# Four attention blocks on one Trainium2 chip: the work between attention layers by tiles of 128 tokens, 32-row picks, planned unused products, offsets for the order of jobs

### What does this kernel compute?

```
x: (4, 512, 128), context: (4, 154, 128), all f32
L0:  x += causal_attention(ln(x)) over 512 own keys + 154 context keys     # 16 heads of 8
     x += gelu(ln(ln(x)) @ w1 + b1) @ w2 + b2
L1:  x += self_attention(ln(x)) @ Wo1 + bo1          # 16 heads of 8, 512 keys
     x += cross_attention(ln(x), context) @ Wo2 + bo2  # 16 heads of 8, 154 keys
     lin, g = split(ln(x) @ Wff1 + bff1);  x += (lin * g * sigmoid(1.702 g)) @ Wff2 + bff2
L2:  x = ln(ln(one_head_attention(x, x) + x) + x)    # one head of 128
     x = ln(ln(one_head_attention(x, context) + x) + x)
     x = ln(gelu(gelu(x @ f0 + b) @ f1 + b) + x)
L3:  x = one_head_attention(x, context) + x
```

### What was edited?

1. The jobs between attention layers (`att`, `stats`, `hat`, `turn`, `bias`, `hid`, `ffn`, `wo`, `lin`, `gate`, `kd`, `vd`) and of the one-head blocks (`qd`, `own`, `Sd`, `pt`, `pv`, `h1`, `h2`, `store`) are of one tile of 128 tokens. The projections to queries, keys and values stay jobs of 256 tokens. `hid`, `lin`, `Sd` and `pt` take rotating banks in place of paired ones. The second product of the gate is one DVE instruction for the four chunks of a tile.
2. Selection matrices are of 32 rows, and products with them run on 32 rows of TensorE; they are built on DVE in place of POOL and ACT. The queries of the cross attention's second half are picked too. The cast of three picked operands goes from DVE to ACT.
3. The numbers of unused products come from the planner, which puts them where it foresees a gap of over 0.8 us before a job that claims a bank.
4. Each group of jobs has an offset of its own in the order (`AHEAD`, some 170 entries). The planner now counts a load of an activation table, and some constants changed.
5. The last weight sets are asked for only after the first sets, the mask and the first broadcasts have landed.

```diff
-PICKED = (("q", 0, 0), ("k", 0, 0), ("kc", 0), ("k", 1, 1))
+PICKED = (("q", 0, 0), ("k", 0, 0), ("kc", 0), ("k", 1, 1), ("q", 2, 1))
+CAST_BY_ACT = (("q", 0, 0), ("k", 0, 0), ("kc", 0))
-SLACK = 0.15
+SLACK = 0.13
+TABLE_LOAD = 1.28
+FILLER = 0.22
+FILLED_SHARE = 0.8
+TABLE_STAY = 1048.6
-STAY = 2.0
+STAY = 1.2
+AHEAD = {
+    ("PV", 0, 0): -8, ("PV", 1, 0): -17, ("PV", 1, 1): -5, ("S", 0, 0): -4, ("S", 1, 0): -6, ("S", 1, 1): -31,
...
-    rank = {(j, i): r + FIRST_HALF_AHEAD * first_half_chain(j) for (j, i), r in rank.items()}
+    rank = {(j, i): r + AHEAD.get(group_of(j), 0.0) for (j, i), r in rank.items()}
...
-    def norm(k, hf, src, affine):
-        add(("stats", k, hf), None, [dve(P, 2), dve(10, 2), ("DVE", 0.3), ("POOL", 0.71 + SEM_HOP)], [src])
-        add(("hat", k, hf), None, [dve_sb(P, 4 if affine else 2), ("DVE", SEM_HOP if affine else 0.0)], [("stats", k, hf)])
+    def norm(k, t, src, affine=True):
+        add(("stats", k, t), None, [("DVE", 0.74), ("POOL", 0.56 + SEM_HOP)], [src])
+        add(("hat", k, t), None, [dve_sb(P, 2 if affine else 1), ("DVE", SEM_HOP)], [("stats", k, t)])
...
-        add(("hid", hf), "AB", [mm(HT, 4), act(HT, 4, 1)], [("turn", 2, hf)])
-        add(("ffn", 0, hf), "R", [mm(D, 8), dve(HT)], [("hid", hf), ("bias", "b2", hf)])
+            add(("hid", t), "R", [mm(P, 4), act(P, 4, 1)], [("turn", 2, t)])
+            add(("ffn", 0, t), "R", [mm(D, 4), dve(P)], [("hid", t), ("bias", "b2", t)])
...
+        if e == "PE" and unit:
+            gap = start - max(clock[e], free[unit])
+            if gap > 0.8:
+                fillers[j] = int(FILLED_SHARE * (gap - 0.2) / FILLER)
...
+            r = slice(KB * g, KB * g + KB)
             for i in range(2):
                 for term in range(3):
-                    mm = pe.matmul(ps[:, i * n:(i + 1) * n], picks[0 if key[0] == "q" else 1][:, term, 2 * g + i, :],
-                                   parts[:, o, term, 0:n], start=(term == 0), stop=(term == 2))
+                    mm = pe.matmul(ps[:, i * n:(i + 1) * n], picks[r, 0 if key[0] == "q" else 1, term, i, :],
+                                   parts[r, o, term, 0:n], start=(term == 0), stop=(term == 2),
+                                   tile_position=(KB * g, 0))
...
-        KEPT_BUSY = {("turn", 8, 0): 11, ("turn", 9, 0): 11, ("turn", 10, 0): 8, ("pv", "m"): 1, ("pt", "c"): 2,
-                     ("pv", "c"): 1, ("Sd", "c"): 1, ("pt", "d"): 2, ("pv", "d"): 1, ("Sd", "d"): 1, ("qd", "c"): 1,
-                     ("qd", "d"): 1, ("h1",): 1, ("h2",): 1}
-        BUSY_BETWEEN_LAYERS = {("turn", 2, 1): 22, ("ffn", 0, 1): 3}
+        def pe_keep_busy(pe, job):
+            ps = claim(pe, job)[:, 0:4 * P].rearrange("p (a t) -> p a t", t=P)
+            for _ in range(FILLERS[job]):
+                pe.matmul(ps, identb[:, :], identb[:, :].unsqueeze(1).to_broadcast([P, 4, P]), start=True, stop=True)
...
             if what == "later":
+                for there in (w_loaded[0], w_loaded[1], mask_loaded, bc_loaded[0]):
+                    sp.wait_ge(there, 16)
                 load_weights(sp, 2)
...
-                await_taken(sp, ("pv", "d"))
-                sp.dma_start(out.rearrange("(t p) d -> p t d", p=P), to[:, :, :]).then_inc(stored, 16)
+                t = job[1]
+                await_taken(sp, ("pv", "d", t))
+                sp.dma_start(out[t * P:(t + 1) * P, :], to[:, t, :]).then_inc(stored, 16)
```

More of the change, by code:

```diff
@@ L189, in dve_sb @@
     def dve_sb(n, count=1):
-        return ("DVE", count * (0.13 + n / 960))
+        return ("DVE", count * (0.19 + n / 960))
     def pool(n, count=1):
@@ L228, in plan @@
     add(("mask",), None, [dve(P)], [("load", "mask")])
[L229 to L232, removed]
+    add(("v_ones",), None, [("DVE", 1.8)], [("hat", 0, TPH - 1)])
+    add(("sels",), None, [("DVE", 2.0)], [])
+    for key, time, after in ((("k", CAUSAL, 1), 0.9, ("sel", "kc", 0, 0)), (("k", SELF, 0), 0.9, ("nm", 0)), (("kc", 1), 0.6, ("nm", 0))):
@@ L233, in plan @@
         add(("ones", *key), None, [("POOL", time)], [after])
-    for i in range(1, 3 * HALVES):
-        add(("qzero", i), None, [("POOL", 1.8)], [("nm", i - 1) if i > 1 else None])
-    add(("col",), "R", [mm(P, 1, False), act(36), pool(4, 4)], [("load", "rows")])
+    for i in range(1, 3 * HALVES - 1):
+        add(("qzero", i), None, [("POOL", 1.8)], [("nm", i - 1) if i > 1 else ("sel", "kc", 0, 0)])
+    add(("col",), "R", [mm(P, 1, False), act(36), act(1), pool(4, 4)], [("load", "rows")])
@@ L237, in plan @@
     for hf in range(HALVES):
-        n = norm(0, hf, ("load", f"x{hf}"), False)
-        add(("turn", 0, hf), "R" if hf else "ACC", [mm(P, 1.05), act(HT)], [n, ("col",)])
+        for t in tiles_of(hf):
+            n = norm(0, t, ("load", f"x{hf}"), False)
+            if hf:
+                jobs[("stats", 0, t)][2].append(("hat", 0, TPH - 1))
+                jobs[n][2].append(("sel", "k", CAUSAL, 0, 0))
+            add(("turn", 0, t), "R", [mm(P, 0.55), act(P, 1, 2)], [n, ("col",)])
+        turned = [("turn", 0, t) for t in tiles_of(hf)]
@@ L259, in plan @@
[L259 to L276, removed]
@@ L284, in plan @@
-        add(("kd", hf), "R", [mm(HT), act(HT)], [("turn", 7, hf)])
-        add(("vd", hf), "R", [mm(P, 2), dve(HT)], [("turn", 7, hf), ("kd", hf)])
+        outs = [[("out", GROUPS * (HALVES * a + hf) + g) for g in range(GROUPS)] for a in range(3)]
+        for t in tiles_of(hf):
+            add(("att", t), None, [dve(P)], outs[CAUSAL])
+            norm(1, t, ("att", t))
+            norm(2, t, ("hat", 1, t), False)
+            add(("bias", "b2", t), None, [pool(P)], [("hat", 2, t)])
+            add(("turn", 2, t), "R", [mm(P, 0.55), act(P, 1, 2)], [("hat", 2, t)])
+            add(("hid", t), "R", [mm(P, 4), act(P, 4, 1)], [("turn", 2, t)])
+            add(("ffn", 0, t), "R", [mm(D, 4), dve(P)], [("hid", t), ("bias", "b2", t)])
+            add(("bias", "bo1", t), None, [pool(P)], [("ffn", 0, t)])
+            norm(3, t, ("ffn", 0, t), False)
+            add(("turn", 3, t), "R", [mm(P, 0.55), act(P, 1, 2)], [("hat", 3, t)])
@@ new lines, in plan @@
+        turned = [("turn", 3, t) for t in tiles_of(hf)]
+        split(("k", SELF, hf), HT, turned)
+        split(("q", SELF, hf), HT, turned)
+        add(("v", SELF, hf), "R", [mm(P, 2), dve(HT)], turned)
+        for t in tiles_of(hf):
+            add(("turn", 11, t), "R", [mm(P, 0.55), act(P)], outs[SELF])
+            add(("wo", SELF, t), "R", [mm(D), dve(P)], [("turn", 11, t), ("bias", "bo1", t)])
+            add(("bias", "bo2", t), None, [pool(P)], [("wo", SELF, t)])
+            norm(4, t, ("wo", SELF, t), False)
+            add(("turn", 4, t), "R", [mm(P, 0.55), act(P, 1, 2)], [("hat", 4, t)])
@@ new lines, in plan @@
+        split(("q", CROSS, hf), HT, [("turn", 4, t) for t in tiles_of(hf)])
+        for t in tiles_of(hf):
+            add(("turn", 12, t), "R", [mm(P, 0.55), act(P)], outs[CROSS])
+            add(("wo", CROSS, t), "R", [mm(D), dve(P)], [("turn", 12, t), ("bias", "bo2", t)])
+            add(("bias", "bff2", t), None, [pool(P)], [("wo", CROSS, t)])
+            norm(5, t, ("wo", CROSS, t), False)
+            add(("turn", 5, t), "R", [mm(P, 0.55), act(P, 1, 2)], [("hat", 5, t)])
+            add(("lin", t), "R", [mm(P, 4), act(P, 4, 1)], [("turn", 5, t)])
+            add(("gate", t), "AB", [mm(P, 4), act(P, 2, 1), act(P, 2, 1), dve(P, 4), dve_sb(FC * P), ("DVE", SEM_HOP)],
+                [("turn", 5, t), ("lin", t)])
+            add(("ffn", 1, t), "R", [mm(D, 4), dve(P)], [("gate", t), ("bias", "bff2", t)])
+            add(("turn", 7, t), "R", [mm(P, 0.55), act(P)], [("ffn", 1, t)])
+            add(("kd", t), "R", [mm(P), act(P)], [("turn", 7, t)])
+            add(("vd", t), "R", [mm(P), dve(P)], [("turn", 7, t), ("kd", t)])
@@ L289, in plan @@
         add(("vx", a), "R", [mm(D, 2), dve(D, 2)], [("kx", a)])
[L290 to L294, removed]
+    last = {}
+    for t in range(OT):
+        add(("qd", "m", t), "R", [mm(P), act(P)], [("turn", 7, i) for i in tiles_of(t)])
+        add(("own", t), "R", [mm(P, 0.55), dve(P)], [("kd", i) for i in tiles_of(t)] + [("qd", "m", t)])
+        add(("bias", "m", t), None, [pool(P)], [("own", t)])
@@ L313, in plan @@
[L313 to L319, removed]
+        for t in range(OT):
+            keys = {"m": [(what, i) for what in ("kd", "vd") for i in range(NT)] + [("own", t)], "c": [("kx", "c"), ("vx", "c")],
+                    "d": [("kx", "d"), ("vx", "d")]}[a]
+            if a != "m":
+                add(("qd", a, t), "R", [mm(P), act(P)], [last[t]])
+            add(("Sd", a, t), "R", [mm(n), dve(n), act(n, 1, 1), ("ACT", 0.1)], [("qd", a, t)] + keys)
+            add(("pt", a, t), "R", [mm(P, 5 if a == "m" else 2.5, False), act(512 if a == "m" else 256)], [("Sd", a, t)])
+            add(("pv", a, t), "R", [mm(D, 4 if a == "m" else 2), dve_sb(P), ("DVE", 0.1 + SEM_HOP)], [("pt", a, t)])
+            if a == "d":
```

(125 more changed lines are left out.)

548 lines of the change are left out of this document (224 added, 324 removed), and 12 rows, old and new, of the table AHEAD.

### What does the profiler show before the change?

The page is one execution under the profiler, slowest core; times in us unless marked ns, Lnnn a source line. Parts: engine busy times, 40 slices in busy tenths (PEclk is TensorE's granted clock), DMA queues, the critical chain, the costliest instruction groups (busy, mean ns, idle before and its releaser), DMA issues.

```text
span 300.6 us, 6193 instructions; the slowest of 8 cores (298.6 to 300.6 us)
## 1 busy us (share of the span) xinstructions
PE 248.6 (83%) x2203; PEld 139.7 (46%) x2203; DVE 173.9 (58%) x492; ACT 168.7 (56%) x289; POOL 52.2 (17%) x123
## 2 busy tenths in 40 slices
PE   0788999999967987697999999987788876859575
PEld 0456675455444534463444444443243565625133
DVE  5578676979922463868688773275362455352431
ACT  5643766566788616034777778868458543403222
POOL 8304233301110111101011020023021200020100
PEclk9999999999999997867999999999979999986879
DMA  6930052110000060012000001201200000000000
GB/s 150 319 120 2 28 152 43 26 34 2 3 0 2 21 181 11 0 52 55 0 3 2 0 2 30 77 2 53 55 0 2 1 2 0 0 0 2 0 0 17
DMA packets 14242, 10.91 MB, mean 36 GB/s; under 512 B 2381, under 2 KB 13831, under 8 KB 14087
## 3 DMA queue, kind: packets, MB, share of 16 engines
q1 hardware_dynamic: 13591, 9.99, 11.9%
q10 hardware_dynamic: 624, 0.54, 0.7%
HBM read 7.41 MB, written 3.12 MB: 35 GB/s over the span
## 4 chain that ended last, share of the span: by engine, by line
PE 59%; DVE 14%; ACT 13%; issue 9%; POOL 2%; ACTq 1%; POOLq 0%; DVEq 0%
PE psum L865 10%; PE psum L835 9%; PE psum L797 6%; DVE mx L1372 5%; PE psum L765 3%; PE psum L877 3%; ACT E L1185 2%; PE psum L895 2%; PE psum L1020 2%; PE psum L733 2%; ACT q_stack L1173 2%; PE psum L861 2%; PE psum L814 2%; PE psum L718 2%; DVE st L1319 2%
## 5 line engine op out<-in xcount | busy, mean ns | idle before, releaser
L1372 DVE TENSOR_REDUCE mx<-psum 128x2 f32<-128x308 f32 (+5 forms) x176 | 94.1, 583 | 24.8 <-PE psum L793 10.0
L1185 ACT ACTIVATE E<-psum 128x1024 f32<-128x1024 f32 (+1 forms) x72 | 70.3, 977 | 32.4 <-PE psum L835 21.0
L1173 ACT COPY q_stack<-psum 2x512 bf16<-2x512 bf16 x48 | 27.5, 572 | 17.7 <-PE psum L814 16.9
L835 PE MATMUL psum<-q_stack,k_stack 114*128 114x256 bf16 (+1 forms) x224 | 35.7, 270 | 0.7 <-ACT hid L1203 0.7
L865 PE MATMUL psum<-E,v_self 128*9 128x256 f32 (+1 forms) x448 | 33.1, 366 | 0.9 <-ACT acc_s L1193 0.6
L797 PE MATMUL psum<-k_stack,q_stack 114*128 114x512 bf16 (+3 forms) x96 | 28.2, 328 | 1.6 <-ACT q_stack L1163 0.3
L1623 POOL TENSOR_SCALAR nm<-mx 128x8 bf16<-128x8 f32 x24 | 5.8, 243 | 128.1 <-DVE mx L1372 78.0
L835 PEld LDWEIGHTS psum<-q_stack,k_stack 114*128 114x128 bf16 x224 | 20.9, 99 | 9.0 <-issue 3.7
L1484 DVE RECIPROCAL rden<-psum 128x8 f32<-128x8 f32 x24 | 4.9, 205 | 27.2 <-PE psum L1020 27.1
L977 PE MATMUL psum<-identb 128*128 128x512 bf16 x68 | 20.3, 427 | 0.0
L1611 POOL TENSOR_TENSOR rs<-ve,nhalf 128x2 f32<-128x2 f32 x17 | 12.1, 712 | 45.3 <-DVE ve L1326 45.3
(11 more groups left out here) (183 smaller groups left out, 428.1 us busy)
## 6 DMA issues: line engine op xcount, KB each, us to landing
q_stack<-q_scratch SPq DMA_DIRECT2D x10, 192.0 KB, 3.3
wset<-in_weights SPq DMA_DIRECT2D x1, 1664.0 KB, 15.1
bc<-in_bc SPq DMA_DIRECT2D x1, 960.0 KB, 11.3
q_scratch<-parts SPq DMA_DIRECT2D x5, 192.0 KB, 2.1
wset<-in_weights SPq DMA_DIRECT2D x1, 832.0 KB, 9.1
k_stack<-k_scratch SPq DMA_DIRECT2D x4, 192.0 KB, 4.1
q_scratch<-parts SPq DMA_DIRECT2D x5, 128.0 KB, 1.9
k_scratch<-parts SPq DMA_DIRECT2D x2, 192.0 KB, 3.0
```

Source lines behind the costliest of these rows:

```text
L835: mm = pe.matmul(ps[:, j * HT:j * HT + HT - q0], k, q, start=True, stop=not masked)
L1173: i = act.copy(q_stack[r:r + NEG, HALVES * a + hf, 4 * g + r // TILE_ROWS:4 * g + 4:2, :], ps.bitcast(BF16)[r:r + NEG, 0:2 * HT].rearrange ...
L1185: r = act.activation(e[:, :, 0:m], ps.rearrange("p (j t) -> p j t", j=4)[:, :, 0:m], ACT.Exp)
L1372: dve.tensor_reduce(o, src, AX.X, ALU.max).then_inc(frees(job), 1)
```

### What were the times without the change?

| | before |
|---|---|
| time, median of 3 runs | 305.85 us (304.89 to 325.55) |
| profiled execution, its own time | 302.48 us |
| its span, slowest core | 300.6 us (cores 298.6 to 300.6) |
| PE busy | 248.6 us (83%), 2203 matmuls |
| DVE busy | 173.9 us (58%), 492 instructions |
| ACT busy | 168.7 us (56%), 289 instructions |
| POOL busy | 52.2 us (17%), 123 instructions |
| mean granted TensorE clock, slowest core | 0.947 of full |
| chain that ended last | PE 59%, DVE 14%, ACT 13%, issue 9% |

### Did it help?

Faster: a run takes 4.1% less time than it did.

The changed kernel takes 292.9 us (median of 4 runs, 292.62 to 293.09) against 305.52 us of the kernel before; the ratio is 0.9593, with a 95% interval of 0.9571 to 0.9615. Each ratio is against runs of the kernel before made beside that kernel, so that a ratio and a plain difference of two times can differ by about 1 us. The profiled execution itself took 292.62 us, with a span of 290.8 us on its slowest core.

A forecast was written before the change was run, and what follows sets the result against it. The prediction took TensorE to bound the attention rounds, and one half's chain standing alone to bound the stretches between layers and the one-head blocks. Savings of 5 + 4 + 3 + 2 + 1 - 1 = 14 us gave 292 us, range 282 to 302.

The forecast's parts named there:

- 5 us from shorter norms between the layers: Between the attention layers, about 85 to 140 us: some seven norms on the chain, each about 0.7 us shorter, 5 us saved.
- 4 from norms: One-head blocks, from about 258 us: two norms with the division save 1.7 us, about 4 us over three such passes.
- 3 from other paired steps in the one-head blocks: One-head blocks: paired scores, exponentials, transposes and values give about 3 us more.
- 2 from the clock: Where TensorE waited and the clock was 0.77 and 0.66: planned products and fewer waits may give back 2 us.
- 1 at the start: Start of the kernel: the smaller setup of the picks gives 1 us.
- less 1 of costs: Whole kernel: doubled instruction counts, the added picks' copies and products ahead of real work cost about 1 us.
- Norms in half the time: Each norm of 2.52 us: about 1.4 us is paired DVE work, a single tile needs half, so about 0.7 us goes.
- the way to a slower kernel: Offsets and unused products misfit the chip: 4 us lost in each of three layers, 2 us in the tail; 306 us.
- The attention rounds: Attention rounds: TensorE is full, 19.80 of 20 us at the full clock, so the change removes almost nothing there.

### Why the time was forecast well and its cause was not

The forecast was 292 us and the kernel takes 292.9. That they agree is luck. The sum that led there, 5 us from shorter norms between the layers, 4 from norms and 3 from other paired steps in the one-head blocks, 2 from the clock, 1 at the start, less 1 of costs, is wrong in most of its terms.

**The main cause.** Two parts of the change carry the gain. The offsets for the order give 2.6%, about 8 us: with the old rule for the order (4.0 added for the first half's chain) in place of the offsets, the changed kernel took 0.9852 of the time before, with them 0.9593. The pick in place of a round trip through DRAM for the last queries gives 1.8%, about 5 us: with it undone alone the ratio was 0.9775. With both undone it was 1.0044, so that tiles, smaller picks and planned unused products by themselves win nothing in the time of the slowest core, and 1.3 us in that of the median core (298.9 against 300.2 us). That the order matters by itself was shown on the kernel before as well: offsets of its own, on jobs of 256 tokens, brought it to 0.9848.

The parts are not independent, though. The offsets gave 1.5% on jobs of 256 tokens and 2.6% on tiles. With the offsets in place the tiles do give something: with TensorE made to wait for both tiles in the one-head blocks the kernel took 0.9690, 1.0% more. The kernel before with the pick and offsets of its own was not run. If the two added up there too it would stand at about 0.967, an estimate from the ratios 0.9848, 0.9593 and 0.9775, each known to about 0.5%; what the tiles add on top would then be about 1% or less. The later weight loads were not undone alone either.

**Norms in half the time: the step that failed.** The prediction took 1.4 us of a norm's 2.52 us as paired work and halved it, for about seven norms on the chain. But the mark `x2`, for two instructions, in the rows it read meant that the kernel before already issued one instruction for each tile. Jobs of one tile issue the same instructions; only two small ones, the addition of epsilon on VectorE and the power on GpSimd, are cut in two. The last tile still leaves after all of them: 2.52 us from statistics to statistics as before. The pass of two norms with the division took 5.71 us for both tiles; now the first tile is through after 5.49 us and the second after 6.18 us, where 1.7 us less was forecast. Between the end of the first layer's last round of attention and the end of the next layer's first round, where 5 us were to be saved, the time was 43.0 us before. In the changed kernel with the old rule it was 42.2 us with the last queries through DRAM and 44.5 us with their pick; only with the offsets did it take 39.1 us, and the kernel before with offsets of its own took 40.8 us. Cutting an instruction saves little: the addition of epsilon took 169 ns (median) for 2 elements and takes 154 ns for 1, twice as often. The Trainium skill, in "VectorE: DVE Perf Modes", section "The TRN2 errata — SBUF-src ops pay a fixed extra latency per instruction", says that a large tile pays a fixed latency once and many small tiles pay it once each; this trace agrees, as the 154 ns for one element show. DVE's busy time rose from 173.9 to 185.8 us.

**The one-head blocks.** Here the tiles give something, as the first goes ahead to TensorE and ScalarE while DVE is on the second. The last stretch, from the end of the last round of attention, fell from 65.6 to 61.0 us; with TensorE made to wait for both tiles it took 64.7 us, and the whole kernel 295.68 us in place of 292.9. The forecast had 4 + 3 us and a part of the clock's 2 us there; it got 4.6 in all.

**In the attention part, the new kernel without offsets and pick loses.** With the old rule and the last queries through DRAM, the last round of attention ended at 238.9 us against 233.9 before the change. The loss lies behind the second layer's first round, which ended at 148.8 us against 149.6. The 5 us lost eat the 5.7 us won behind (59.9 against 65.6 us), a loss which the prediction had only as the way to a slower kernel. It was read in one execution, which took 308.17 us where the median is 305.69, so a part of it is that execution's. Which of tiles, casts and planned products makes it was not tried.

**The order and the pick had no gain in the sum.** The offsets entered only as the way to a slower kernel, with 12 us lost in attention, and the pick's copies as part of a cost of 1 us. Signs of both stood in the trace of the kernel before. From 100 to 150 us, 17.3% of the chain that ends last, 8.7 us, are maxima of the scores, 3.1 us of it among norms, projections and splits; after the change they are 6.4%. That it is the place of the maxima through which the offsets work is argued from these shares and not shown. The queries' way through DRAM showed in the table of DMA issues, 2.1 us there and 3.3 us back. The clock adds to its price: with the round trip TensorE was busy for 3.06 us of 5 and then ran at 0.54 and 0.50 of its clock over 10 us, where it had 1.00 and 0.66 with the pick. The Trainium skill, in "TensorE: Matmul & The Clock Gate", section "What's actually happening", has the clock follow how busy the engine has been; here the trace agrees, with the lower clock behind the window of 3.06 us.

**The clock.** The unused products were worth 1.0% against having none (0.9692 against 0.9593), 2 to 3 us, all of it behind the last round of attention, where 2 us were forecast. This is not what the change brought, as the kernel before had 68 of its own; what those were worth was not measured.

**The start.** 1 us was forecast from the smaller setup. By medians over the cores, the first maximum of the scores came at 18.9 us with the old rule for the order, against 20.8 before the change, but at 22.2 us with the offsets. The first round of attention ended at 41.7 us after the change and at 41.0 before it, and at 45.7 us with the old rule. So nothing was won here.

**The attention rounds** were called full, with almost nothing to remove. They were full, and yet the first eight ended 4.7 us earlier (101.9 against 106.6 us): with the old rule for the order they ended at 106.7, so it was the offsets that moved them. An engine at 9 tenths can be busy with what isn't needed next.

### What carries over to other kernels?

Before halving a time that is marked as two instructions, see what the second of them waits for: splitting a job helps only where another engine can start on the first part, and it adds work to the engine that was shared. Look at which ready work stands in front of the chain on a busy engine, as its order can be worth more than its length. And when a number comes out right, undo each part alone: here the part that was forecast to carry the gain carried none by itself, and what it does give shows only with the order fitted to it.

### What did the runs show of the hardware?

Unused products at the very start raised the clock early, and it fell again. The changed kernel makes 23 of them before its first projections. Windows of the changed kernel with the old rule, then of the changed kernel:

```profile
0.00:10.00 10.00, 7.13 (x20) 2.41 (x20) 4.19 (x29) 2.01 (x5) 3.04 (x15) 1.00 0.51 147
10.00:20.00 10.00, 7.77 (x49) 4.78 (x49) 9.07 (x24) 5.74 (x13) 4.04 (x4) 0.86 0.96 293
20.00:30.00 10.00, 9.23 (x66) 6.28 (x64) 5.86 (x12) 3.22 (x5) 2.13 (x5) 0.50 0.02 4
```

```profile
0.00:10.00 10.00, 7.83 (x23) 2.81 (x24) 4.06 (x29) 1.99 (x4) 3.04 (x15) 1.00 0.52 156
10.00:20.00 10.00, 8.38 (x65) 5.10 (x65) 7.57 (x29) 6.07 (x14) 3.79 (x4) 0.91 0.93 288
20.00:30.00 10.00, 9.42 (x77) 5.88 (x76) 8.79 (x18) 3.11 (x7) 2.13 (x5) 0.75 0.00 0
```

The granted clock fell, to half for a whole stretch in the first kernel, although TensorE was busy for 7.13 and 7.77 of 10 us in the two before it. The changed kernel without unused products shows a clock of 1.00 in all three windows, but the durations of its products tell of the lower level until about 26 us. Here are four products of the same form and then the product with the mask, first in the changed kernel, then in the one without unused products:

```profile
12.56 1.10 PE L806 MATMUL psum<-fm,wset 128*128 128x256 f32 x4 [0.16 <-issue]
24.32 0.31 PE L875 MATMUL psum<-maskb,identb 128*128 128x128 bf16 x1
25.17 0.22 PE L875 MATMUL psum<-maskb,identb 128*128 128x128 bf16 x1
```

```profile
10.62 2.04 PE L806 MATMUL psum<-fm,wset 128*128 128x256 f32 x4 [0.70 <-issue]
25.61 0.31 PE L875 MATMUL psum<-maskb,identb 128*128 128x128 bf16 x1
26.34 0.22 PE L875 MATMUL psum<-maskb,identb 128*128 128x128 bf16 x1
```

With the unused products the projections at 12.56 us ran at the upper level, in 1.10 us in place of 2.04; then the clock fell and was back at 25 us. Without them TensorE worked at the lower level until 26 us. The section of the Trainium skill on the clock, "What's actually happening" in "TensorE: Matmul & The Clock Gate", would have a busy engine keep its clock; in the rows with unused products it fell although the engine was busy for 7.77 and 8.38 of 10 us, and so the trace does not agree. The first round of attention ended at 41.7 us with and at 41.6 us without them, so in the changed kernel they neither helped nor cost at the start. What they did under the old rule (45.7 us) was not tried. The profile of the kernel before shows 1.00 from the start too, and its four products of this form at 12.32 us took 2.08 us. So a clock of 1.00 at the very start of these profiles is to be checked by the duration of a product.

A selection product over 32 rows takes as long as one over 128: for 256 columns a mean of 296 ns over 96 of them, where those over 128 rows took 292 ns (48) and 272 ns (24). For 154 columns it is 224 against 278 ns, but not at the same clock: half of those of before ran at about 14 us, behind the slow products at 12.32 us. The Trainium skill says so of a single product in "TensorE: Matmul & The Clock Gate", section "Why this matters for your kernels"; the trace agrees. What the smaller picks can save is setup: in the first 10 us POOL is busy for 3.04 us in place of 8.85, and ACT for 1.99 in place of 6.73.
